# Nine weight and bias transfers move behind the stacks of batch 0's fourth group in SyncE's DMA queue

**Trace summary.** The page is one execution under the profiler, slowest core; times in us unless marked ns, Lnnn a source line. Parts: engine busy times, 40 slices in busy tenths (PEclk is TensorE's granted clock), DMA queues, the critical chain, the costliest instruction groups (busy, mean ns, idle before and its releaser), DMA issues.

```text
span 319.7 us, 5297 instructions
## 1 busy us (share of the span) xinstructions
PE 273.4 (86%) x2012; PEld 217.4 (68%) x2012; DVE 211.9 (66%) x368; ACT 176.7 (55%) x329; POOL 89.2 (28%) x108
## 2 busy tenths in 40 slices
PE   0786884499879799999897899998999999889995
PEld 0682753369547588777586578676887788678884
DVE  6767773257557868894749668966477766465854
ACT  3232652346846468676536486856374887625622
POOL 5551100010112125743002139530003165154100
PEclk9998799579779799999999999999999999999999
DMA  6047899121125901120527301112348000000000
GB/s 206 1 134 144 205 277 113 37 52 54 23 66 116 230 11 58 19 77 1 103 93 215 48 26 51 47 30 63 47 112 163 2 1 2 0 0 2 2 33 33
DMA packets 16456, 23.16 MB, mean 72 GB/s; under 512 B 2528, under 2 KB 9184, under 8 KB 16416
## 3 DMA queue, kind: packets, MB, share of 16 engines
q1 hardware_dynamic: 13360, 17.31, 24.2%
q10 hardware_dynamic: 3072, 5.52, 6.0%
HBM read 12.07 MB, written 1.05 MB: 41 GB/s over the span
## 4 chain that ended last, share of the span: by engine, by line
PE 52%; DVE 13%; DMA 9%; POOL 8%; ACT 8%; issue 6%; SPq 3%; ACTq 0%; POOLq 0%; DVEq 0%
PE work_ps L618 11%; DMA k_stack<-kp_l 8%; PE s L669 6%; PE om L700 6%; PE s L690 5%; PE work_ps L622 5%; DVE neg_max L1408 5%; PE work_ps L605 3%; ACT probs L1104 2%; PE s L618 2%; PE om L676 2%; SPq L520 2%; POOL max_cols L1724 1%; POOL ft L1768 1%; DVE k_stack L1528 1%
## 5 line engine op out<-in xcount | busy, mean ns | idle before, releaser
L1408 DVE TENSOR_REDUCE neg_max<-s 128x1 f32<-128x512 f32 x128 | 83.8, 683 | 22.7 <-PE s L669 22.1
L1104 ACT ACTIVATE probs<-s 128x512 f32<-128x512 f32 x128 | 75.7, 600 | 33.8 <-PE s L690 33.4
L669 PE MATMUL s<-k_stack,q_stack 96*128 96x512 f32 x128 | 54.6, 460 | 11.4 <-DMA k_stack<-kp_l 6.9
L690 PE MATMUL s<-q_stack,k_stack 128*128 128x256 f32 x256 | 57.6, 309 | 2.8 <-ACT probs L1104 1.8
L690 PEld LDWEIGHTS s<-q_stack,k_stack 128*128 128x128 f32 x256 | 45.5, 202 | 10.1 <-ACT probs L1104 3.3
L669 PEld LDWEIGHTS s<-k_stack,q_stack 96*128 96x128 f32 x128 | 24.4, 205 | 28.5 <-DVE neg_max L1408 11.2
L700 PE MATMUL om<-probs,vals 128*17 128x256 f32 x512 | 36.0, 404 | 0.0
L1724 POOL CAST max_cols<-neg_max 128x8 fp32r<-128x8 f32 x16 | 5.8, 365 | 97.4 <-DVE neg_max L1408 97.4
L1096 ACT ACTIVATE q_stack<-om 8x1024 fp32r<-8x1024 f32 x16 | 16.3, 1018 | 8.8 <-PE om L676 8.5
L700 PEld LDWEIGHTS om<-probs,vals 128*17 128x17 f32 x512 | 12.4, 100 | 12.1 <-issue 2.9
L1419 DVE TENSOR_TENSOR y_l<-work_ps,y_h 128x512 fp32r<-128x512 f32 x12 | 8.3, 690 | 13.2 <-ACT y_h L1118 13.2
(11 more groups left out here) (290 smaller groups left out, 680.6 us busy)
## 6 DMA issues: line engine op xcount, KB each, us to landing
k_stack<-kp_h SPq DMA_DIRECT2D x32, 128.0 KB
cx<-in_ctx_t_dram SPq DMA_DIRECT2D x4, 512.0 KB, 4.6
k_stack<-kp_l SPq DMA_DIRECT2D x16, 128.0 KB
q_stack<-qp_h SPq DMA_DIRECT2D x32, 64.0 KB
pcx<-in_ctx_dram ACTq DMA_DIRECT2D x3, 512.0 KB, 4.8
pT_raw<-in_ctx_t_dram ACTq DMA_DIRECT2D x3, 512.0 KB, 9.3
xz<-in_x_dram SPq DMA_DIRECT2D x5, 256.0 KB, 4.1
q_stack<-qp_l SPq DMA_DIRECT2D x16, 64.0 KB
```

The costliest lines, as they stand in the source:

```text
L669: pe.matmul(s1[:, s1_bank(b, SLOTS * g + s), :], q_stack[0:ROW_MAX, hd, chunk(t)], k_stack[0:ROW_MAX, hd, :], start=True, stop=True).then_ ...
L690: mm = pe.matmul(s2[:, s2_bank(b, SLOTS * g + s), i * LQ:(i + 1) * LQ], k_stack[:, hd, chunk(k)], q_stack[:, hd, :], start=True, stop=True)
L1104: act.activation(probs[:, g % 2, s // 2, k:k + 2, :], s2[:, s2_bank(b, SLOTS * g + s), :].rearrange("p (k n) -> p k n", k=2), ACT.Exp).the ...
L1408: dve.tensor_reduce(neg_max[:, g % 2, s % 2, s // 2:s // 2 + 1], s1[:, s1_bank(b, SLOTS * g + s), :], AX.X, ALU.max, negate=True).then_inc ...
```

**Timings so far.**

| quantity | value |
|---|---|
| median of 3 runs (lowest to highest) | 322.86 us (322.31 to 325.26) |
| profiled execution: its time, its span | 321.41 us, 319.7 us |
| TensorE matmuls, busy | 273.4 us (86%) |
| VectorE, ScalarE, GpSimd, busy | 211.9, 176.7, 89.2 us |
| chain of waits, share of the transfer of k_stack from kp_l | 8% of the span |
| TensorE's granted clock, slice from 56 to 64 us | 5 tenths of full speed |

**Computes.**

```
x: (4, 256, 256), ctx: (4, 512, 256), all float32, D = 256, H = 16
z = layer_norm(x); q = z @ q_w + q_b; k = ctx @ k_w + k_b; v = ctx @ v_w + v_b
o = softmax(q k^T / 4, per head) v
h = x + o @ cproj_w + cproj_b
h = h + gelu(layer_norm(h) @ fc_w + fc_b) @ proj_w + proj_b
out = h + alpha * softmax((h l1_q^T)(ctx l1_k^T)^T / 16) (ctx l1_v^T) l1_o^T
```

**Modification.** SyncE's prologue ended with thirteen loads ahead of `stack_group(0, 3)`. The first four (`l1_q`, `l1_k`, `l1_v`, `l1_o`, 256 KB each) stay there. The other nine are now issued right after `stack_group(0, 3)`, in the same order and in the same queue: `cproj_w` in four parts (64 KB each), `fc_w` (1024 KB), the two broadcast biases `cb` and `pb` (128 KB each), `alpha` (0.5 KB) and `proj_w` (1024 KB).

```diff
--- before.py
+++ after.py
@@ -560,6 +560,8 @@
                     sp.dma_start(raw_l1[i], w.rearrange("(p c) n -> p c n", c=DC)).then_inc(wa_in, 16)
                 for i, w in ((2, l1_v), (3, l1_o)):
                     sp.dma_start(raw_l1[i], w.rearrange("(c p) n -> p c n", p=P)).then_inc(wo_in, 16)
+
+            def late_weights():
                 for g in range(NG):
 
                     sp.dma_start(raw_c[rows_of(g), g // 2, :], cproj_w.rearrange("(j x d) n -> x j d n", j=GH, x=NG)[g]).then_inc(wc_in, 16)
@@ -572,6 +574,7 @@
             def iteration(b, first, last):
                 if first:
                     stack_group(0, 3)
+                    late_weights()
                     for g in range(3):
                         stack_group(1, g)
                     return
```

**Predicted.** The prediction took the kernel to be bound, at batch 0's fourth group, by the transfer of its last stack. Its terms, 6.9 + 1.5 - 1, gave about 7.4 us saved and 315.5 us, range 311.5 to 319.5.

**Outcome.** New time over old: 0.958, so faster.

The changed kernel took 310.10 us (median of 4 runs, 308.42 to 313.87) against 322.69 us (322.31 to 325.26): ratio 0.958, interval 0.949 to 0.966. Each ratio compares only executions in the faster of two states, so it is not the quotient of the two medians. That there is a gain is clear; its size is less so: the medians differ by 12.6 and by 8.5 us, and the two intervals don't meet.

A forecast was written before the change was run, and what follows sets the result against it.

The forecast's parts named there:

- What bounds the kernel here: Batch 0's fourth group: a transfer bounds it; TensorE idles 6.86 us until the last stack lands at 59.48 us.
- Why the stacks were late: SyncE's queue: slots free from 38.30 us, but weights still being issued and queue full; first stack DMA through at 44.04 us.
- The wait goes whole, 6.9 us: TensorE at the fourth group: stacks land near 50 us, TensorE arrives at 52.6 us, so 6.9 us are saved.
- The clock gives "perhaps 1 to 2 us": TensorE after the wait: granted clock fell to 5 tenths; without the wait 1 to 2 us of slow matmuls are saved.
- Batch 1's first stacks give back about 1 us: Stacks of batch 1's first group meet the end of the nine moved loads, losing about 1 us.
- The other side, a backlog that eats the gain: Weights' backlog delays batch 1's stacks and projections by the amount won, leaving about 323.5 us; within 1% was given 0.10.

**Why the prediction missed its size.**

The main cause of the measured outcome is the end of TensorE's wait for the stacks of batch 0's fourth group, and with it of the lower clock that the idle time brought. With the nine loads behind them the last of these stacks was issued at 42.64 us in place of 47.83 us and had landed by 51.84 us in place of 59.43 us, before TensorE came for it at 52.40 us. Two traces with the same start put it at 7.08 us for the wait and 3.89 us for the matmuls right behind it, of 13.1 us in all. With the loads left in their new places and only 5.86 us of idle time put back at that point, the kernel took 322.5 us, 0.75% more than the kernel before measured beside it: the gain is gone whole. With a hold of the same length in which TensorE did useless matmuls it took 318.7 us, 0.8% less than the kernel before measured beside it, and 5.85 us more than the changed kernel measured beside it.

The 13.1 us is the difference of one pair of traces, and the changed one is the fastest measured; the medians differ by 12.6 us in the first measurement and by 8.5 us in the second. Nor is the wait to be expected in every execution of the kernel before: in the trace with extra matmuls ahead of the wait, and nothing else changed, TensorE came to slot 16 only at 58.35 us, with the stacks already landed. That may be why the second gain is smaller; it wasn't tested.

The prediction forecast 315.5 us with a range of 311.5 to 319.5. The first measurement gave 310.1 us, below the range; a second one gave 312.9 us, inside it. Point by point:

- **What bounds the kernel here: right.** It named the idle time of 6.86 us at slot 16, set by a stack DMA that landed at 59.43 us, 11.60 us after its issue.
- **Why the stacks were late: right as far as it was tested.** It said that their slots were free at 38.6 us and that SyncE was still issuing weights, with its queue full. It put the first stack DMA at 44.04 us; the queue's timeline has the first pair begin at 41.57 us and last 3.57 us, so a part of the delay lay in these issues themselves. What held them up no run shows. In the changed kernel the first stack DMA begins at 38.75 us and the last is issued at 42.64 us (forecast: 38.6 and 42.5). They had landed by 51.84 us at the latest (forecast: near 50). That two halves of the loads each suffice was not foreseen: with only `fc_w` and `proj_w` behind the stacks the kernel took 312.1 us, with only the seven small loads behind them 313.3 us, and neither trace has the wait. The Trainium skill's page "DMA: Bandwidth & Descriptors", section "Two DMAs through the same engine are not ordered", says that within one queue of one DMA engine descriptors start in order, though they are pipelined. The traces fit that: the same copy took 11.60 us to land behind the loads and 7.19 us in a later group away from them. They don't tell such an order from shared bandwidth.
- **The wait goes whole, 6.9 us: right.** TensorE has no wait at slot 16, and its first tile comes 7.08 us earlier. The landing had less room than forecast: 7.19 us was taken for the last transfer, and it may have needed up to 9.20 us (42.64 to 51.84).
- **The clock gives "perhaps 1 to 2 us", 1.5 in the sum: this is the step that failed.** It was read off one digit of the profile's page and not worked out. The same matmuls of slots 16 to 18 took 8.01 us at a granted clock of 0.52 before and 4.12 us at 1.00 after: 3.89 us, more than twice the term. Their busy time alone shrank by 3.20 us (7.32 to 4.12); the other 0.69 us is a pause without a visible wait. The term was to be had beforehand from rows: in the kernel before, the projections from 61.95 us on start 0.43 us apart, and the same kind from 75.56 us on, where the clock was full, 0.24 us apart.
- **Batch 1's first stacks give back about 1 us: wrong.** Slots 18 to 24 take 7.38 us in both traces, and TensorE's first tile of slot 24 waits for no DMA. `fc_w` and `proj_w` landed 6.7 and 10.8 us after their issue in one trace, 6.7 and 11.8 us in the other, faster than the 8.2 and 15.6 us that the prediction took.
- **The other side, a backlog that eats the gain: did not come.** From slot 40 to the end the two traces take the same (216.78 and 216.65 us), so nothing was given back later in this pair. In the other trace of the changed kernel this part took 220.75 us, with a mean granted clock of 0.99; why isn't known.

With 7.1 in place of 6.9, 3.9 in place of 1.5 and 0 in place of 1 the sum is 11.0 us. Taken from the 322.86 us that the prediction started from, that is 311.9 us, just inside its range and 1.8 us above the first measurement. The remaining 2.0 us of the two traces lie in slots 24 to 40 (28.05 before, 26.05 after), where the clock falls again in both. Whether they belong to the change is open. Slots 24 to 32 took 13.8 to 14.1 us in four traces without the wait, but 17.25 us at a granted clock of 0.73 in a fifth that had no wait either, the one with only the small loads behind the stacks; with idle time they took 15.24 and 17.20 us, and 15.28 us in the kernel before with its wait filled.

That the lower clock at slot 16 follows the idle time is shown by the two holds: 0.59 for the 6.28 us behind the idle one, 1.00 for the 3.88 us behind the busy one. That it isn't the order of the transfers is shown by the kernel before with matmuls put ahead of its wait: every transfer in its old place, no idle time, and slots 16 to 18 in 3.88 us at 1.00. Idle time is not the only thing ahead of a lower clock, though: in the kernel before TensorE was busy without a break from 74.87 to 84 us, and from 82 to 84 us the granted clock was 0.50. The Trainium skill's page "TensorE: Matmul & The Clock Gate", section "Part 1: The HAM clock gate", says that TensorE has two levels, 1.2 and 2.4 GHz, and that "activity releases the throttle"; it gives 426.7 and 215.7 ns from one matmul of 512 columns to the next. The traces agree at the lower level and are somewhat longer at the full one: in slot 16 the 512-column projections start 0.43 us apart before (61.95, 62.38, 62.81 us) and 0.23 to 0.24 us apart after (53.34, 53.58, 53.81 us).

The scatter of the measurements (308.4 to 315.5 us for the changed kernel in eight runs) goes only in part with the mean granted clock of the execution: it was 0.982 in the shortest and 0.946 in the longest, but 313.9 us and 311.2 us stand at 0.973 and 0.972. Why the clock falls in some executions ahead of slot 16 and not in others wasn't tested.

**What to carry to other kernels.**

In a queue that serves both urgent and idle transfers, issue the urgent ones as soon as their slots are free, and put the loads that are needed much later behind them; look in the timeline of the issuing engine for an issue of unusual length, as a sign that it is being held up. When a wait of TensorE of several microseconds is taken away, price the matmuls behind it as well: take the rows that stand at the lower clock, and only those, halve them, and count the difference. Here it was 3.9 us behind a wait of 6.9 us, and 2.2 us behind an idle time of 5.9 us put back at the same place. To test such a theory put the idle time back by itself, and once more with work in it; a fill that must fit inside a wait is a poor test, since the wait moves from run to run.

**What the runs showed of the hardware.**

- An issue can be held up: behind thirteen loads and the earlier stacks, a pair of DMA issues of SyncE took 3.57 us, where it took 1.25 us with nothing but the four `l1` loads ahead. In another execution with the same queue it took 1.51 us, and the issues of `cb` and `alpha` ahead of it 1.44 and 0.80 us in place of 0.47 and 0.68 us.
- In one trace each, 5.9 us of idle time at one point came with 12.2 us more up to slot 40 (5.86 + 43.84 against 37.55), and the same hold with matmuls in it with 5.7 us more (5.92 + 37.28 against 37.55). Of the 12.2 us, 3.1 us lie in slots 24 to 32, which took as long in one kernel without any hold.
- The granted clock can fall while TensorE is busy: in the kernel before it was 0.50 from 82 to 84 us, with TensorE busy all the time since 74.87 us.
- Eight runs of one program spread by 2.3%, and the shortest and the longest differ in the mean granted clock by 0.036.
